# Layer 1's block-diagonal keys: 16 transfers between SBUF places instead of 8 masked multiplications

### What is the reference?

```python
def _L1_xattn_ref(query, key, value, Wq, bq, Wk, bk, Wv, bv, Wo, bo):
    ...
    q = _split_heads(query @ Wq.T + bq)
    k = _split_heads(key @ Wk.T + bk)
    v = _split_heads(value @ Wv.T + bv)
    scores = jnp.einsum('bhqd,bhkd->bhqk', q, k) / np.sqrt(DK).astype(np.float32)
    attn = jax.nn.softmax(scores, axis=-1)
    ...

x = x + _L0_xattn_ref(_layernorm(x, axis=-1), ctx_1024, ctx_1024, ...)
x = x + _L0_ffn_ref(_layernorm(x, axis=-1), ...)
x = x + _L1_xattn_ref(_layernorm(x, axis=-1), ctx_1024, ctx_1024, ...)
x = x + _L1_ffn_ref(_layernorm(x, axis=-1), ...)
```

### What was edited?

Layer 1's keys get one buffer of 128 x 4096, which GpSimd sets to zero once, ahead of the zeroing of layer 1's values. When layer 1's keys have been copied, SyncE issues 16 transfers, one for each head and half of the partitions: 8 partitions, in each 8 pieces of 64 numbers (256 bytes), from `k_swap` into the blocks of the diagonal. The scores of run 4 wait for all 16; those of runs 5 to 7 no longer wait for keys. The 8 products of runs 4 to 7 are gone from GpSimd. The 8 products of layer 0 stay.

```diff
--- before.py
+++ after.py
@@ -109,7 +109,9 @@
 
 
         k_swap = [sb(f"k_swap{l}", [P, TILES, 2, SEQ]) for l in range(LAYERS)]
-        k_bd = [sb(f"k_bd{i}", [P, 2, HALF, SEQ]) for i in range(RUNS)]
+        k_bd_first = [sb(f"k_bd{t}", [P, 2, HALF, SEQ]) for t in range(TILES)]
+        k_bd_second = sb("k_bd_second", [P, TILES, 2, HALF, SEQ])
+        k_bd = [k_bd_first[t][:] for t in range(TILES)] + [k_bd_second[:, t] for t in range(TILES)]
         v_bd = [sb(f"v_bd{l}", [P, TILES, 2, HALF, VBLOCK]) for l in range(LAYERS)]
         xn = [sb(f"xn{i}", [P, D]) for i in range(RUNS)]
         xn_t = [sb(f"xn_t{j}", [P, P]) for j in (0, 1)]
@@ -262,11 +264,11 @@
 
 
         k_ready, k_copied, k_built, k_first_built = sem("k_ready"), sem("k_copied"), sem("k_built"), sem("k_first_built")
+        second_zeroed, second_spread = sem("second_zeroed"), sem("second_spread")
         v_ready, v_placed = sem("v_ready"), sem("v_placed")
         Wq, Wk, Wv = ([weight[f"L{l}_xattn_W{n}"] for l in range(LAYERS)] for n in "qkv")
 
         KEY_PIECES = [(0, slice(0, 1), o_bank), (0, slice(1, TILES), d_bank), (1, slice(0, TILES), d_bank)]
-        piece_of_run = lambda l, t: 2 if l else min(t, 1)
 
         def project_keys(pe, c):
             l, tiles, bank = KEY_PIECES[c]
@@ -299,11 +301,23 @@
         def build_keys(engine, i, s, built):
 
             l, t = RUN_AT[i]
-            engine.wait_ge(k_copied, piece_of_run(l, t) + 1)
+            engine.wait_ge(k_copied, min(t, 1) + 1)
             if i == 0:
                 engine.wait_ge(mask_loaded, 16)
             engine.tensor_tensor(k_bd[i][:, s], k_swap[l][:, t, s, :].unsqueeze(1).to_broadcast([P, HALF, SEQ]),
                                  mask[:].unsqueeze(2).to_broadcast([P, HALF, SEQ]), ALU.mult).then_inc(built, 1)
+
+        def zero_second_keys(pool):
+            pool.memset(k_bd_second[:], 0.0).then_inc(second_zeroed, 1)
+
+        def spread_second_keys(sp):
+
+            sp.wait_ge(k_copied, 3)
+            sp.wait_ge(second_zeroed, 1)
+            for hh in (0, 1):
+                for h in range(HALF):
+                    rows = slice(SEQ * hh + DH * h, SEQ * hh + DH * (h + 1))
+                    sp.dma_start(k_bd_second[rows, :, :, h, :], k_swap[1][rows]).then_inc(second_spread, 16)
 
         def project_values(pe, l):
             if l:
@@ -400,8 +414,10 @@
                 pe.wait_ge(q_copied, i + 1)
                 if i == 0:
                     pe.wait_ge(k_first_built, 2)
-                else:
+                elif i < TILES:
                     pe.wait_ge(k_built, 2 * i)
+                elif i == TILES:
+                    pe.wait_ge(second_spread, 16 * HEADS)
             if i:
 
                 pe.wait_ge(shifted_ready, 2 * (i - 1) + s + 1)
@@ -837,6 +853,7 @@
                 sp.dma_start(router_rows[:], row_router.partition_broadcast(P)).then_inc(route_loaded, 16)
                 sp.dma_start(w_down_bias[:], down_bias).then_inc(route_loaded, 16)
                 sp.dma_start(w_down[:], down.rearrange("e i h -> i e h")).then_inc(down_loaded, 16)
+                spread_second_keys(sp)
                 for g in range(HALVES):
                     sp.wait_ge(accumulated, HALF_TILES * MAIN_PER_HALF * (g + 1))
                     tiles = slice(g * HALF_TILES, (g + 1) * HALF_TILES)
@@ -1105,17 +1122,12 @@
                 build_keys(pool, 2, 1, k_built)
                 build_keys(pool, 3, 0, k_built)
                 build_keys(pool, 3, 1, k_built)
+                zero_second_keys(pool)
                 zero_values(pool, 1)
                 mix_factor(pool, 0)
-                build_keys(pool, 4, 0, k_built)
                 mix_factor(pool, 1)
-                build_keys(pool, 4, 1, k_built)
-                build_keys(pool, 5, 0, k_built)
-                build_keys(pool, 5, 1, k_built)
                 attend_factor(pool, 4)
                 mix_factor(pool, 2)
-                build_keys(pool, 6, 0, k_built)
-                build_keys(pool, 6, 1, k_built)
                 attend_factor(pool, 5)
                 mix_factor(pool, 3)
                 add_bias(pool, 0)
@@ -1126,9 +1138,7 @@
                 add_bias(pool, 2)
                 split_lo(pool, 2)
                 attend_factor(pool, 7)
-                build_keys(pool, 7, 0, k_built)
                 add_bias(pool, 3)
-                build_keys(pool, 7, 1, k_built)
                 split_lo(pool, 3)
                 moe_factor(pool, 0)
                 moe_rest(pool, 0)
```

### Where does the old version spend its time?

The page is one execution under the profiler, slowest core; times in us unless marked ns, Lnnn a source line. Parts: engine busy times, 40 slices in busy tenths (PEclk is TensorE's granted clock), DMA queues, the critical chain, the costliest instruction groups (busy, mean ns, idle before and its releaser), DMA issues.

```text
span 87.6 us, 2020 instructions; the slowest of 8 cores (85.8 to 87.6 us)
## 1 busy us (share of the span) xinstructions
PE 73.1 (83%) x662; PEld 54.0 (62%) x662; DVE 70.9 (81%) x224; ACT 59.1 (67%) x158; POOL 49.3 (56%) x75
## 2 busy tenths in 40 slices
PE   4986198988979698778989699978999999999830
PEld 3735145744645486633555467557899998999620
DVE  3137199999989997999999889972699999998970
ACT  0636094837999678593659848889979984688400
POOL 7334999991207949646992796052596268400330
PEclk9999999999999999999999999999999999999998
DMA  1998788000000000000000000000000000010002
GB/s 21 260 219 113 198 286 227 7 0 0 7 4 4 0 0 7 0 0 4 0 0 0 0 7 0 0 0 7 0 0 0 4 4 7 0 49 11 0 0 60
DMA packets 4490, 3.30 MB, mean 38 GB/s; under 512 B 760, under 2 KB 4224, under 8 KB 4480
## 3 DMA queue, kind: packets, MB, share of 16 engines
q1 hardware_dynamic: 4048, 3.04, 14.0%
q10 hardware_dynamic: 432, 0.14, 0.6%
HBM read 2.91 MB, written 0.26 MB: 36 GB/s over the span
## 4 chain that ended last, share of the span: by engine, by line
DVE 34%; PE 30%; POOL 11%; issue 8%; DMA 7%; ACT 5%; ACTq 1%; POOLq 1%; DVEq 0%
DVE shifted L420 7%; DMA mask<-in_head_mask 7%; PE score_bank L771 7%; DVE neg_max L412 6%; DVE xn L182 6%; POOL attend_rstd L178 3%; POOL k_bd L305 3%; PE c_bank L727 3%; DVE xf L182 2%; PE e_bank L727 2%; DVE k_act L567 2%; PE c_bank L728 2%; PE e_bank L728 2%; PE c_bank L729 2%; PE e_bank L729 2%
## 5 line engine op out<-in xcount | busy, mean ns | idle before, releaser
L305 POOL TENSOR_TENSOR k_bd<-k_swap,mask 128x512 f32<-128x512 f32 x15 | 15.9, 1081 | 4.7 <-ACT k_swap L294 2.5
L408 PE MATMUL score_bank<-k_bd,q_stat 128*128 128x512 f32 x32 | 16.9, 609 | 0.9 <-DVE shifted L420 0.9
L428 ACT ACTIVATE probs<-shifted 128x512 f32<-128x512 f32 x16 | 9.9, 631 | 4.7 <-DVE shifted L420 4.6
L412 DVE TENSOR_REDUCE neg_max<-score_bank 128x8 f32<-128x512 f32 x16 | 12.0, 753 | 0.5 <-PE score_bank L408 0.3
L420 DVE TENSOR_TENSOR shifted<-score_bank,neg_max 128x512 f32<-128x512 f32 x16 | 11.0, 686 | 0.3
L182 DVE TENSOR_SCALAR xn<-x_all,attend_moments,attend_rstd 128x128 f32<-128x128 f32 x8 | 7.4, 925 | 3.8 <-POOL attend_rstd L178 3.7
L436 PE MATMUL turn_bank<-ident,probs 128*128 128x128 f32 x64 | 9.6, 278 | 0.5 <-ACT probs L428 0.3
L436 PEld LDWEIGHTS turn_bank<-ident,probs 128*128 128x128 f32 x64 | 7.2, 141 | 3.7 <-ACT probs L428 2.9
L444 ACT COPY probs_t<-turn_bank 128x512 f32<-128x512 f32 x16 | 9.0, 593 | 0.6 <-PE turn_bank L436 0.6
L771 PE MATMUL score_bank<-w_down,act_e 128*128 128x128 f32 x64 | 9.1, 277 | 0.4 <-DVE x_all L812 0.3
L771 PEld LDWEIGHTS score_bank<-w_down,act_e 128*128 128x128 f32 x64 | 8.0, 191 | 0.7 <-issue 0.7
(11 more groups left out here) (155 smaller groups left out, 202.7 us busy)
## 6 DMA issues: line engine op xcount, KB each, us to landing
w_gate_up<-in_gate_up SPq DMA_DIRECT2D x1, 1024.0 KB, 10.7
w_down<-in_down SPq DMA_DIRECT2D x1, 512.0 KB, 5.7
w_sq<-in_squares SPq DMA_DIRECT2D x1, 448.0 KB, 6.7
ctx_sb<-in_ctx_t SPq DMA_DIRECT2D x1, 256.0 KB, 3.1
out<-x_all SPq DMA_DIRECT2D x2, 128.0 KB, 2.0
w_sq<-in_squares SPq DMA_DIRECT2D x1, 192.0 KB, 3.8
x_all<-in_x SPq DMA_DIRECT2D x1, 192.0 KB, 4.5
x_all<-in_x ACTq DMA_DIRECT2D x1, 64.0 KB, 3.3
```

Source lines behind the costliest of these rows:

```text
L305: engine.tensor_tensor(k_bd[i][:, s], k_swap[l][:, t, s, :].unsqueeze(1).to_broadcast([P, HALF, SEQ]), mask[:].unsqueeze(2).to_broadcast([ ...
L408: pe.matmul(score_banks[s][:], q_stat[i % 2][:, 2 * s:2 * s + 2, :], k_bd[i][:, s], start=True, stop=True).then_inc(scores_ready, 1)
L412: dve.tensor_reduce(neg_max[:, i, s * HALF:(s + 1) * HALF], score_banks[s][:].rearrange("p (h k) -> p h k", k=SEQ), AX.X, ALU.max, negate= ...
L428: act.activation(probs[i % 2][:, s], shifted[i % 2][:, s], ACT.Exp, scale=SCALE).then_inc(probs_ready, 1)
```

### How long did it take before?

| | |
|---|---|
| time, median of 3 | 88.94 us (88.87 to 89.15) |
| profiled execution: span of its slowest core (no other time of it is recorded) | 87.6 us (cores 85.8 to 87.6) |
| VectorE (DVE) busy | 70.9 us, 81% |
| TensorE (PE) busy | 73.1 us, 83% |
| ScalarE (ACT) busy | 59.1 us, 67% |
| GpSimd (POOL) busy | 49.3 us, 56% |
| products with the mask on POOL | x15, 15.9 us |
| chain that ended last | DVE 34%, PE 30%, POOL 11%, issue 8%, DMA 7%, ACT 5% |

### Did it help?

The edit cost 7.0% of the run time.

The change made the kernel 7.0% slower: 95.47 us (median of 4, 95.25 to 95.63) against 89.05 us for the kernel before on the same chip, ratio 1.070 with a 95% interval of 1.066 to 1.075. The profiled execution took 95.63 us; the spans of its cores lie between 92.3 and 93.9 us. In some executions of a kernel a core or more runs some per cent longer at a lower granted TensorE clock; such executions stand in no ratio here, and of a profiled one among them another core is read.

A forecast was written before the change was run, and what follows sets the result against it. From 25 to 52 us the kernel was taken as bound by VectorE, with TensorE waiting for its results. Sum: 88.94 - 1.3 (first scores) - 0.4 (later xn) + 0.5 (lost in expert stage) = 87.7 us, range 86.8 to 89.4.

The forecast's parts named there:

- The relief of VectorE: VectorE operations held up beside GpSimd's multiplications, 25 to 52 us: about 3 us excess in all, perhaps half reaching the end.
- The memset was to delay the placing of the values, the key copy and one norm by about 0.3 us: Memset, estimated 3.6 us, ahead of zeroing layer 1's values, which then ends near 23.6 us and not 20; delay about 0.3 us.
- Issues were to follow each other every 0.47 us: 16 transfers from the key copy near 26.9 us: one issue every 0.47 us, the sixteenth starting near 34.0 us.
- the last transfer to land near 36.1 us: Before layer 1's first scores: sixteenth issue near 34.0 us plus 2.0 us to land, all there near 36.1 us.
- the forecast 0.4: At layer 1's first scores, possible near 35.7 us: transfers are the last thing waited for, by some 0.4 us, leaving 1.3 gain.
- The strongest way to the other side: Short 256-byte pieces lengthen issue or landing: at 0.62 us an issue, last lands near 38.5, end near 89.7 us; slower 0.21.

### Why was the prediction wrong?

Forecast were 87.7 us (86.8 to 89.4) and a chance of 0.68 for faster. Measured were 95.47 us against 89.05. The main cause of the outcome is two waits of nearly equal price, both made by the change: a normalisation on VectorE (the fourth xn, that of run 3) waits for the memset of the new key buffer, where it was put, and TensorE waits for the chain of 16 issues. With the memset moved behind the zeroing of the values, the ratio to the kernel before fell from 1.070 to 1.018; with one transfer instead of 16 it fell to 1.016; with both it was 0.967. That is -3.3% for GpSimd's relief, +4.9% for the memset (1.016 - 0.967) and +5.1% for the transfers (1.018 - 0.967), in sum +6.7% of the 7.0 measured; what is left is within the intervals of about one per cent.

The same in the times of the slowest cores' profiled executions:

| us | before | changed | one transfer, memset moved |
|---|---|---|---|
| fourth xn on VectorE starts | 16.77 | 17.39 | 16.76 |
| it ends | 19.56 | 22.91 | 19.56 |
| layer 1's keys are copied | 26.61 | 31.13 | 26.61 |
| TensorE has reached the scores of run 4, the first of layer 1 | 37.44 | 40.38 | 35.69 |
| they begin | 37.44 | 44.43 | 35.69 |
| span | 87.6 | 93.9 | 84.2 |

Of the 6.3 us between the first two spans 0.6 lie ahead of the fourth xn, before the first changed instruction runs.

**The relief of VectorE: right, and too low.** The prediction had that operations of VectorE are held up beside GpSimd's products with the mask, by about 3 us in all, of which half reaches the end. Held up were five of them by 3.8 us. From the key copy to the first scores it takes 10.8 us before, 9.25 in the changed kernel and 9.1 with one transfer and the memset moved, 1.75 us less, and behind the scores the latter gains as much again (50.2 to 48.5 us). The end moved by 3.3%, near 3 us, where the terms of the forecast summed to 1.2; so more than half reached it. How much of that comes from VectorE being let through, and how much from GpSimd's norm factors being ready sooner, wasn't separated: before, VectorE waits 3.7 us in all for the factors of attention, and 2.0 us with one transfer and the memset moved.

**The memset was to delay the placing of the values, the key copy and one norm by about 0.3 us: the first step that failed.** Its length was right (3.6 forecast, 3.51 measured), and it was judged by what stands behind it in GpSimd's order. But the fourth xn on VectorE lies beside it, and this xn had taken 2.79 us in the kernel before, where an xn without company takes 0.35. That row was there and wasn't read. xn ends when the memsets end: held for 5.3 to 6.25 us on the cores of the changed kernel, and for as long in the kernel before with nothing but the memset added. TensorE runs out of work meanwhile, its granted clock falls (to 0.81 over 9 us on the slowest core), and the stretch from the end of xn to the key copy grows from 7.05 to 8.2 us. On core 0, whose clock stayed at 1.00 there, that stretch took 7.06. The key copy ended 4.5 us later than before, of which 0.6 are the later start, and not 0.3. The Trainium skill, page "SBUF — State Buffer", section "Who interferes with whom", says that VectorE and GpSimd share one pair of ports, that a tensor_scalar may take the pair, and that the one who comes second is blocked and not slowed. The trace agrees that xn, a tensor_scalar, is blocked and not slowed: it ends 0.08 us behind the memsets. On who comes second it differs: xn started 0.18 us ahead of the first memset (17.39 against 17.57), while a product still ran, and yet came behind both memsets. With the memset 0.5 us behind the other one, xn was through before it began.

**Issues were to follow each other every 0.47 us, and the last transfer to land near 36.1 us: the second step that failed.** The issues came every 0.73 us, so the sixteenth started 11.0 us after the first and not near 7. The 0.47 came from loads over 128 partitions out of HBM; a transfer of 8 partitions within SBUF isn't their like. Even among the loads two issues took 3.91 and 1.77 us, and weren't counted in. The forecast's own sum was off by little beside this: 34.0 and 2.0 give 36.0 and not 36.1 us, and at 0.62 us an issue the last lands at 38.2 and not 38.5. The landing was right: 2.2 us against 2.0. So TensorE, ready at 40.38 us, waited 4.05 us instead of the forecast 0.4.

**The strongest way to the other side was named, and priced too low.** The prediction had it that short pieces of 256 bytes could make an issue 0.62 us long, with an end at 89.7 us. The issue is longer, but the pieces aren't why: with half as many it took the same 0.686 us. The price left out the clock: behind the wait it was granted at 0.56, and from the first scores to the end the slowest core of the changed kernel needs 49.5 us where those with one transfer need 48.5, 1.0 us more. With the memset moved, the transfers alone make the kernel 1.8% slower.

### What carries over to other kernels?

Work that is moved off an engine must be priced where its replacement lands: read which instruction of the other engines runs beside it in time, not only what follows it in its own order. A VectorE instruction that is many times longer than its like in the kernel before (2.79 against 0.35 us) marks a place where GpSimd must not get more work before that wait is priced. Sixteen small transfers are a serial chain on the queue that issues them, and their interval has to be taken from a transfer of the same kind, or counted as unknown.

### What did the runs show of the hardware?

- A VectorE instruction that waits behind GpSimd is let in at some boundaries between two GpSimd instructions and not at others. It was let in between products that followed each other without a gap: in the kernel before, xf (the normalisation ahead of the mixing stage) got through at the end of the first of three, 1.04 us each, and k_act (a squaring) at the end of the second. Timeline of GpSimd and VectorE in the kernel before:

```profile
28.47 3.09 POOL L305 TENSOR_TENSOR k_bd<-k_swap,mask 128x512 f32<-128x512 f32 x3
...
28.54 1.06 DVE L182 TENSOR_SCALAR xf<-x_all,mix_moments,mix_rstd 128x128 f32<-128x128 f32 x1
29.52 1.14 DVE L567 TENSOR_TENSOR k_act<-relu_k 128x128 f32<-128x128 f32 x1
```

It wasn't let in ahead of a memset that followed without a gap, behind a product or behind a memset: the last 0.9 us of a product, 3.5 and 1.8 us of memset held one xn for 6.25 us. Where the next was a short memset that first waits for a semaphore, 0.06 us later, xn was through after 2.80 us. Why a memset is unlike a product here isn't shown.
- Not all of VectorE is held by a memset. With one transfer and the memset moved, the add of x_all and attn at 22.38 us took 0.29 us beside the memset of 20.05 to 23.57, while the squaring k_act beside a product had taken 1.14 us before. The Trainium skill, page "SBUF — State Buffer", section "Who interferes with whom", says that an instruction with two SBUF inputs contends with GpSimd's reads and not with one that only writes; by that rule, the trace agrees in both.
- A transfer over 8 partitions within SBUF is issued in 0.69 us, against 0.43 us for a load over 128 partitions, nearly whatever its pieces: 64 or 32 of 256 bytes 0.69, 8 of 2,048 bytes 0.625.
- TensorE's granted clock fell behind stretches in which it had little to do. Behind about 4 us without a matmul it was 0.56 to 0.76 over 6.6 us on the eight cores, and from the first scores to the end the slowest core took 1.0 us more. With the fourth xn held up it fell on seven cores of eight, to 0.72 to 0.82 over 9 us, and the stretch from the end of xn to the key copy took 7.7 to 8.5 us there; on the eighth it stayed at 1.00, and the stretch took 7.06 us, as before. That is less than the doubled times of single matmuls suggest; that other engines share the path there is a likely reason, not a shown one.
